# The first norm's averaging product ahead of y1's products, its squared mean on ScalarE, and one w2 block later

### What is the reference?

```python
# layer 0: masked, grouped (4 groups), w1 1x1, w2 3x3, w3 1x1
out = relu(gconv(x * m1, w1, 0))
out = out * m2
out = relu(gconv(out, w2, 1))
out = out * m2
out = relu(gconv(out, w3, 0) + x)
# layer 1: z is the output of layer 0
mu = jnp.mean(z, axis=(1, 2, 3), keepdims=True)
var = jnp.var(z, axis=(1, 2, 3), keepdims=True)
x = (z - mu) * jax.lax.rsqrt(var + EPS)
y = jnp.einsum('bchw,mc->bmhw', x, W_down)     # 8 rows: y1
r = jnp.einsum('bmhw,mc->bchw', y, W_down)
z = z + GAIN * r
# layer 2 starts with t, p, g = Wt z, Wp z, Wg z (128 x 1024 each)
```

### What does the change do?

Three things change. The squared mean of each partition is made by ScalarE (`Square`) into a third column of `z_mv`, where VectorE had multiplied and added it to the variance in place; TensorE adds it with a second averaging product into the same PSUM column. The averaging products stand ahead of the y1 products, where the one before stood behind them; VectorE copies one averaged column instead of two, and makes both of its z_low tiles after y1_b. And the third block of `w2bd_h` is written after both halves of c1_h, where it was written ahead of c1m.

```diff
--- before.py
+++ after.py
@@ -105,8 +105,8 @@
         z_h = sb("z_h", [P, KT, N], f32r)
         z_l = sb("z_l", [P, KT, N], f32r)
         z_st = sb("z_st", [P, 2 * KT, 6])
-        z_mv = sb("z_mv", [P, 2])
-        z_gl = sb("z_gl", [P, 2])
+        z_mv = sb("z_mv", [P, 3])
+        z_gl = sb("z_gl", [P, 1])
         z_nv = sb("z_nv", [P, 1])
         z_ve = sb("z_ve", [P, 1])
         z_rs = sb("z_rs", [P, 1])
@@ -491,6 +491,8 @@
             act.wait_ge(wdg_ready, 1)
             act.wait_ge(sell_ready, 1)
             nc.scalar.copy(ew_h[:, :], ew[:, :]).then_inc(ewh_ready, 1)
+            act.wait_ge(zmv_done, 1)
+            nc.scalar.activation(z_mv[:, 2:3], z_mv[:, 0:1], ACT.Square).then_inc(zq_done, 1)
             nc.scalar.activation(ew_lo[:, :], ew[:, :], ACT.Identity, scale=sel_l[:, 0:1]).then_inc(ewlo_ready, 1)
 
             act.wait_ge(y1_done, 2)
@@ -644,8 +646,9 @@
             nc.vector.tensor_copy(w1v[MID:P, :, OC:2 * OC], w1c[MID:P]).then_inc(w1_ready, 1)
             dve.wait_ge(w2ch_ready, 1)
             dve.wait_ge(bms_ready, 3)
-            for i in expand(w2bd_h, w2c_h[:, :]):
-                i.then_inc(w2bdh_ready, 1)
+            high_blocks = expand(w2bd_h, w2c_h[:, :])
+            for _ in range(2):
+                next(high_blocks).then_inc(w2bdh_ready, 1)
             low(w2c_l[:, :], w2c, w2c_h[:, :]).then_inc(w2cl_ready, 1)
             dve.wait_ge(w2cl_ready, 1)
             low_blocks = expand(w2bd_l, w2c_l[:, :])
@@ -704,25 +708,20 @@
             for i in STATS_ORDER:
                 stats(i)
             dve.wait_ge(zst_done, 2 * KT)
-            nc.vector.bn_aggr(z_mv[:, :], z_st[:, :, :].rearrange("p i s -> p (i s)")).then_inc(zmv_done, 1)
-            dve.wait_ge(zmv_done, 1)
-
-            nc.vector.scalar_tensor_tensor(out=z_mv[:, 1:2], in0=z_mv[:, 0:1], scalar=z_mv[:, 0:1], in1=z_mv[:, 1:2],
-                                           op0=ALU.mult, op1=ALU.add).then_inc(zq_done, 1)
+            nc.vector.bn_aggr(z_mv[:, 0:2], z_st[:, :, :].rearrange("p i s -> p (i s)")).then_inc(zmv_done, 1)
             dve.wait_ge(zavg_done, 1)
-            nc.vector.tensor_copy(z_gl[:, :], ps[:, ZAVG_BANK, 0:2]).then_inc(zgl_done, 1)
+            nc.vector.tensor_copy(z_gl[:, :], ps[:, ZAVG_BANK, 0:1]).then_inc(zgl_done, 1)
             dve.wait_ge(zgl_done, 1)
-            nc.vector.scalar_tensor_tensor(out=z_nv[:, :], in0=z_gl[:, 0:1], scalar=z_gl[:, 0:1], in1=z_gl[:, 1:2],
+            nc.vector.scalar_tensor_tensor(out=z_nv[:, :], in0=z_gl[:, 0:1], scalar=z_gl[:, 0:1], in1=ps[:, ZAVG_BANK, 1:2],
                                            op0=ALU.mult, op1=ALU.subtract).then_inc(znv_done, 1)
             dve.wait_ge(znv_done, 1)
             nc.vector.tensor_scalar(z_ve[:, :], z_nv[:, :], -1.0, L1_EPS, ALU.mult, ALU.add).then_inc(zve_done, 1)
-            z_low(2)
-
             dve.wait_ge(zrs_done, 1)
             nc.vector.tensor_scalar(z_nm[:, :], z_gl[:, 0:1], z_rs[:, 0:1], -1.0, ALU.mult, ALU.mult).then_inc(znm_done, 1)
             dve.wait_ge(znm_done, 1)
             dve.wait_ge(wsum_ready, 1)
             nc.vector.tensor_scalar(y1_b[:, :], wsum[:, :], z_nm[:, 0:1], None, ALU.mult).then_inc(y1b_done, 1)
+            z_low(2)
             z_low(3)
             dve.wait_ge(selh_ready, 1)
             dve.wait_ge(ewh_ready, 1)
@@ -952,12 +951,13 @@
                            start=(start and dx == 0), stop=(stop and dx == TAP - 1), skip_group_check=True)
                 return i
 
-            pe.wait_ge(w2bdh_ready, 3)
+            pe.wait_ge(w2bdh_ready, 2)
             pe.wait_ge(w2bdl_ready, 2)
             for n, r in enumerate(CONV2_ROWS):
                 pe.wait_ge(c1h_ready, n + 1)
                 conv2(w2bd_h, 0, c1_h, r, start=(n == 0))
                 conv2(w2bd_l, 0, c1_h, r)
+            pe.wait_ge(w2bdh_ready, 3)
             pe.wait_ge(c1h2_ready, 2)
             conv2(w2bd_h, 1, c1_h)
             pe.wait_ge(w2bdl_ready, 3)
@@ -1028,6 +1028,12 @@
                     pe.wait_ge(za_done, 1 + ZA_ORDER.index(3))
                 project_high(G2, GCOL, i)
 
+            pe.wait_ge(const_ready, N_CONST)
+            pe.wait_ge(e_ready, 1)
+            pe.wait_ge(zq_done, 1)
+            mm(ps[:, ZAVG_BANK, 0:2], mean_w[:, :], z_mv[:, 0:2], start=True, stop=True)
+            mm(ps[:, ZAVG_BANK, 1:2], mean_w[:, :], z_mv[:, 2:3], start=False, stop=True, skip_group_check=True).then_inc(zavg_done, 1)
+
             for i in range(2 * KT):
                 pe.wait_ge(z_ready[i], 1)
             for k in range(KT):
@@ -1035,11 +1041,6 @@
                     i = mm(ps[rows(h), Y1_BANK, :], wdt4[:, k, 0:MID], z[:, k, hs(h)], start=(k == 0), stop=(k == KT - 1))
                     if k == KT - 1:
                         i.then_inc(y1_done, 1)
-
-            pe.wait_ge(const_ready, N_CONST)
-            pe.wait_ge(e_ready, 1)
-            pe.wait_ge(zq_done, 1)
-            mm(ps[:, ZAVG_BANK, 0:2], mean_w[:, :], z_mv[:, :], start=True, stop=True).then_inc(zavg_done, 1)
 
             for b, cols in ((T2, TCOL), (P2, PCOL), (G2, GCOL)):
                 project_high(b, cols, Z_ORDER[3])
```

### What does the profiler show before the change?

How to read it: one execution, slowest core, us unless ns; L and a number is a source line. 1 busy time by engine, 2 the same in 40 slices (tenths; PEclk the granted TensorE clock), 3 DMA queues, 4 the chain that set the end, 5 groups by cost and what they waited for, 6 DMA issues and landing times.

```text
span 90.9 us, 1337 instructions
## 1 busy us (share of the span) xinstructions
PE 81.5 (90%) x448; PEld 62.5 (69%) x450; DVE 67.0 (74%) x156; ACT 51.5 (57%) x96; POOL 32.2 (35%) x48
## 2 busy tenths in 40 slices
PE   3979999999986998999999999999998999999500
PEld 1323877683745886889898999999956888478300
DVE  5669965995587882999295759876699979695840
ACT  4153252991066839997794949810028537796630
POOL 6911373895304403911969552200040000001250
PEclk9999999999999999999999999999999999999997
DMA  1898000000000000000000000000000000000183
GB/s 20 337 398 310 0 0 0 0 0 0 0 4 0 7 0 0 0 0 0 7 4 0 0 0 0 0 0 7 0 0 0 0 0 0 0 0 0 48 288 130
DMA packets 2278, 3.54 MB, mean 39 GB/s; under 512 B 224, under 2 KB 1760, under 8 KB 2272
## 3 DMA queue, kind: packets, MB, share of 16 engines
q1 hardware_dynamic: 2128, 3.31, 10.1%
q10 hardware_dynamic: 144, 0.16, 0.6%
HBM read 2.42 MB, written 1.05 MB: 38 GB/s over the span
## 4 chain that ended last, share of the span: by engine, by line
PE 63%; DVE 10%; issue 6%; POOL 6%; ACT 5%; DMA 5%; ACTq 0%; DVEq 0%; POOLq 0%
PE ps L1126 13%; PE ps L1205 10%; PE ps L1108 8%; PE ps L1093 7%; PE ps L951 5%; DMA pa<-in_pack_a 5%; PE ps L1085 4%; POOL z_l L396 3%; PE ps L1251 2%; PE ps L940 2%; DVE bn_st L796 2%; PE ps L1012 2%; PE ps L931 2%; PE ps L1244 2%; DVE nmx L747 1%
## 5 line engine op out<-in xcount | busy, mean ns | idle before, releaser
L747 DVE TENSOR_REDUCE nmx<-ps 128x1 f32<-128x1024 f32 x8 | 9.8, 1222 | 5.6 <-PE ps L1093 5.6
L522 ACT CAST et_h<-ps 128x512 fp32r<-128x512 f32 x16 | 8.6, 589 | 3.5 <-PE ps L1108 2.9
L628 DVE TENSOR_TENSOR et_l<-ps,et_h 128x512 fp32r<-128x512 f32 x16 | 10.2, 681 | 0.4 <-ACT et_h L522 0.4
L516 ACT ACTIVATE ex<-ps,nmx 128x1024 f32<-128x1024 f32 x8 | 9.1, 1132 | 1.7 <-DVE nmx L747 1.7
L931 PE MATMUL ps<-warm 128*128 128x512 bf16 x22 | 7.1, 464 | 1.5 <-POOL warm L342 1.4
L1108 PE MATMUL ps<-ident,ex 128*128 128x128 f32 x64 | 8.4, 274 | 0.0
L1108 PEld LDWEIGHTS ps<-ident,ex 128*128 128x128 f32 x64 | 7.3, 140 | 1.0 <-issue 0.2
L422 POOL TENSOR_TENSOR v<-x_sb,z 128x512 f32<-128x512 f32 x4 | 5.2, 1303 | 5.1 <-ACT x_sb L528 5.0
L1085 PE MATMUL ps<-p_h,t_h 128*128 128x512 f32 x16 | 6.6, 414 | 0.3 <-ACT ex L516 0.3
L1093 PE MATMUL ps<-p_l,t_h 128*128 128x512 f32 x16 | 6.3, 395 | 0.0
L1093 PE MATMUL ps<-p_h,t_l 128*128 128x512 f32 x16 | 6.3, 393 | 0.0
(11 more groups left out here) (202 smaller groups left out, 208.0 us busy)
## 6 DMA issues: line engine op xcount, KB each, us to landing
x_sb<-in_x SPq DMA_DIRECT2D x2, 512.0 KB, 4.6
out<-z SPq DMA_DIRECT2D x4, 128.0 KB, 2.0
out<-z SPq DMA_DIRECT2D x2, 256.0 KB, 2.5
w2t_sb<-in_w2t SPq DMA_DIRECT2D x1, 384.0 KB, 5.6
w3t_sb<-in_w3t SPq DMA_DIRECT2D x1, 384.0 KB, 5.9
pb<-in_pack_b SPq DMA_DIRECT2D x1, 164.0 KB, 5.0
pa<-in_pack_a ACTq DMA_DIRECT2D x1, 152.0 KB, 4.3
wz_sb<-in_wz2t SPq DMA_DIRECT2D x1, 128.0 KB, 5.5
```

What stands on the lines that cost most here:

```text
L516: nc.scalar.activation(ex[:, i % 2, :], pair(SCORE[i]), ACT.Exp, bias=nmx[:, i:i + 1], accum_out=rsum[:, i:i + 1]).then_inc(ex_done, 1)
L522: nc.scalar.copy(et_h[:, b * HT:(b + 1) * HT, ms(i)], bank(TRANS + b).rearrange("p (j n) -> p j n", j=HT)).then_inc(eth_ready, 1)
L628: return nc.vector.tensor_tensor(dst, src, as32(high), ALU.subtract)
L747: nc.vector.tensor_reduce(nmx[:, i:i + 1], pair(SCORE[i]), axis=AX.X, op=ALU.max, negate=True).then_inc(mx_done, 1)
```

### What were the times without the change?

| | us |
|---|---|
| time, median of 3 executions | 93.32 (92.88 to 93.4) |
| the profiled execution's own time | 92.96 |
| its span | 90.9 |
| TensorE busy | 81.5 (90%) |
| VectorE busy | 67.0 (74%) |
| ScalarE busy | 51.5 (57%) |
| GpSimd busy | 32.2 (35%) |

### What happened to the run time?

Faster: a run takes 1.2% less time than it did.

| | before | after |
|---|---|---|
| median, us | 93.10 (92.82 to 93.40) | 92.05 (91.88 to 92.32) |
| span of the profiled execution, us | 90.9 | 89.9 |

The ratio of after to before is 0.988, with a 95% interval of 0.984 to 0.992: the change made the kernel faster by 1.2%, or 1.05 us between the medians.

What follows compares the result with a forecast made beforehand. The prediction took the middle of the first norm to bound the kernel where the change acts. A 1.0 us gain there less 0.35 us lost in conv2 made 0.65 us less: 92.7 us, between 92.2 and 93.3.

Steps and rivals of the forecast that it cites:

- held VectorE until 21.68 us: First norm: the one-column VectorE product behind the aggregate held VectorE until then; the mean product started only at 23.00.
- the square on ScalarE: First norm: ScalarE, free after ew_h, squares the mean in about 0.2 us; mean products follow the high products at about 21.1.
- TensorE's order sets the end: First norm up to the gain product: VectorE has its work ready by about 26.3 to 27.0, so TensorE's own order decides.
- The root, forecast to end 1.6 to 2 us earlier: First norm: the reciprocal root, which ended at 25.07 us, ends some 1.6 to 2 us earlier.
- The rival by which VectorE's order would set the gain product: First norm: VectorE, not TensorE, sets the gain product; 0.2 us saved, 0.47 lost in conv2, 93.6 us; no separate chance given.
- The size of the norm's gain: First norm: both TensorE stalls, 1.29 us, go and the second mean product costs about 0.25; gain 1.0 us.
- two stalls of 1.29 us: TensorE in the first norm: late low products (0.36 us) and late gain product (0.93 us), both to go.
- the second averaging product: TensorE in the first norm: the added mean product costs about 0.25 us, as the first with its follow-up spacing took 0.24.
- The first stall: TensorE, first norm: the last three low products began 0.36 us late, at 26.22 for a regular start at about 25.86.
- The second: TensorE, first norm: the stall in which the gain product began 0.93 us late, counted from about 27.02.
- The w2 part: Conv2: the third w2 block (0.47 us of VectorE), moved ahead of c1_l, ends conv2 and all that follows about 0.35 us later.
- the start of c1m: VectorE between conv1 and conv2: busy until conv1 ended, so c1m starts only about 0.1 us earlier.

### Why the prediction had the main mechanism right and the gain too small

**The main cause.** The kernel became faster (92.05 us after 93.10, ratio 0.988) because TensorE no longer waits in the stretch between the first norm's mean and the first gain product, the one that adds norm and residual to p2. Its averaging product had stood behind the y1 products (1.94 us), and its result is the start of a long relay: variance on VectorE, root on GpSimd, y1_b, y1, y1s, gain product. With the product ahead of y1's, TensorE does y1, the last high and all low products while the relay runs. The stage of the norm, from VectorE's first sum of z to the start of the gain product, went from 12.53 to 11.26 us. With both averaging products put back behind y1's, everything else as changed, it took 12.83 us and the kernel 93.45 us, ratio 1.0058: without the new place nothing of the gain is left.

**Two conditions, not one.** The new place is worth its full price only because the squared mean is ready in time. With the square back on VectorE, in a form that reads two tensors from SBUF, it took 1.19 us for one column, since GpSimd was in the middle of its z_l; TensorE waited 0.60 us by the profile (0.76 counted from start to start), the stage took 11.86 us and the kernel 92.47 us, ratio 0.996. The prediction had read the 1.20 us of that product as the thing that "held VectorE until 21.68 us" and expected the square on ScalarE to take about 0.2 us and the averaging to start right behind the high products; it took 0.20, and no wait was left. With a VectorE form that reads one tensor the square took 0.21 us beside the same GpSimd instruction, and the kernel 91.91 us, ratio 0.9897, as fast as the changed one within the intervals.

**TensorE's order sets the end: right.** The prediction said that VectorE, with two z_low, ews and y1s behind the root, would still be in time. In the changed kernel the first y1s was ready at about 26.37 us, 0.6 us ahead of the gain product at 26.98, which started right behind the last low product. The root, forecast to end 1.6 to 2 us earlier, ended 1.92 earlier on the clock and 2.22 counted from the first z sum. With one of the two z_low put back between the variance and the root, the root took 0.97 instead of 0.57 us, VectorE began y1s within 0.11 us of the same point of the stage, the stage took 11.22 us and the ratio was 0.9881: VectorE's new order has no part in the gain. The rival by which VectorE's order would set the gain product, and only 0.2 us be saved, did not come about.

**The size of the norm's gain: the step that failed.** The prediction summed it as two stalls of 1.29 us less 0.25 for the second averaging product, 1.0 us. It was 1.36 us:

- The stalls were 1.41 us. The eight low products have a start every 0.23 us; from their first start at 24.71 us the gain product's regular start is 26.54, and it came at 27.95. In the changed kernel the same way took 1.83 us (25.15 to 26.98), exactly that. The first stall (0.36 us, up to 26.22) was right. The second was counted from 27.02 and put at 0.93 us; three starts of 0.23 us behind 26.22 lead to 26.91, so it was 1.04.
- The second averaging product cost 0.14 us net, not 0.25: from the first z sum to the first low product it went from 9.29 to 9.43 us. The prediction took the 0.24 us from the start of the one averaging product to that of the large product behind it as the price of one more. Ahead of y1's products one took 0.28 us (22.16 to 22.44, with the square back on VectorE) and two took 0.44 (21.36 to 21.80), so one more is 0.16. Behind y1's products the estimate would nearly have held: there one took 0.24 before the change, and two took 0.46 in the kernel that had both put back (23.64 to 24.10).
- The interval between the gain product and the first scores of the attention shrank by 0.09 us, a term that the prediction did not have: after a wait the second product pair came 0.54 us behind the first (27.95 to 28.49), without one 0.45 (26.98 to 27.43).

**The w2 part: right in kind, a little larger.** The prediction said that the third block of conv2's high weights, moved behind c1_h, delays c1_l and with it conv2 by 0.35 us. It was 0.42 us from the start of c1m (conv1's masked sums) to that of c2 (conv2's result; 5.94 to 6.36), and with only this block moved the kernel took 93.21 us against 93.02, ratio 1.0029. The missed step is the start of c1m, which was forecast 0.1 us earlier because VectorE was busy until then. It did not come earlier: 2.06 us behind conv1's start before, 2.07 after, although VectorE now stood idle for 0.58 us ahead of it. It waited for conv1's sums, whose last product ended, by the trace's modelled end, 0.13 us ahead of it (7.48 us, and 0.12 before the change, 7.61). With this block left in its old place and all else as changed the kernel took 91.37 us, ratio 0.9837; so the faster kernel is the changed one without its w2 part.

**The sum and the range.** 1.36 less 0.42 gives 0.94 us by stages, the medians 1.05 us; the forecast was 0.65. In addition the forecast subtracted from 93.32 us, the median of three executions, where four gave 93.10. The two together took the 92.05 us below the lower bound of 92.2: 93.32 less 0.94 is 92.38, still inside the range. The gain was underrated, and a range that hangs on a median of three needs a few tenths for that median alone.

**What the traces say of the slow one-column product.** In three kernels it ended where GpSimd's z_l did: 21.68 against 21.66 us before, 22.01 against 21.99 with the square back on VectorE, and 22.76 against 22.74 in the kernel with only the w2 block moved. A VectorE product of the same form and shape took 0.22 us in the kernel before while GpSimd stood idle (23.61). In the page SBUF — State Buffer of the Trainium skill, the section "Who interferes with whom" says that a VectorE instruction with two SBUF inputs contends with a GpSimd instruction that reads SBUF, since its second input comes through a read interface that the two engines share, and that the order of issue decides which of them is blocked. By that rule, the traces agree in both directions: the two-tensor product at 20.82 us waited for z_l, the one-tensor product at 21.17 us did not (0.21 us), and GpSimd's root took 0.97 us behind a two-tensor z_low of VectorE that had started 0.16 us ahead of it, against 0.57 us without it.

### What carries over to other kernels?

A product whose result opens a relay over other engines belongs ahead of bulk products that nobody waits for yet, and its input then has to be ready at that point: a square that came too late gave back 0.60 of the 1.27 us. Before a tiny VectorE operation on such a path is called slow, see what GpSimd does beside it and whether a form with one tensor input (0.21 us here, for one column), or ScalarE (0.20), will do. To size a stall of TensorE, count from start to start of the products around it and not from their modelled ends: the idle times of the profile before add up to 0.98 us (0.21 and 0.77), the starts to 1.41. Leave a block of weights where it is as long as its engine has nothing better to do than wait: ahead of c1m it cost nothing, behind it 0.42 us.

### What was not expected of the hardware?

A one-column VectorE product took 1.19 to 1.21 us in three kernels, and 0.21 us in a form with one tensor input at the same place; GpSimd's one-column root took 0.97 us beside a VectorE product of two SBUF tensors and 0.57 us without one. A larger operation shows the same: in the changed kernel the third block of conv2's low weights, started at 9.67 us while GpSimd's copy ran from 9.49 to 10.25, took 0.98 us instead of 0.55, and c1, conv1's masked result, which had taken 1.11 us beside that copy, took 0.68 behind it. A second averaging product of one column took 0.16 us of TensorE's order ahead of the y1 products and 0.22 behind them.
